# The maxima of the first attention group placed between the steps of the projection ahead of it, with the fixed rows loaded first and the stores held from item 14

**Profiler page.** How to read it: one execution, slowest core, us unless ns; L and a number is a source line. 1 busy time by engine, 2 the same in 40 slices (tenths; PEclk the granted TensorE clock), 3 DMA queues, 4 the chain that set the end, 5 groups by cost and what they waited for, 6 DMA issues and landing times. The chain is left out here.

```text
span 634.2 us, 12003 instructions; the slowest of 8 cores (628.7 to 634.2 us)
## 1 busy us (share of the span) xinstructions
PE 556.5 (88%) x4507; PEld 345.5 (54%) x4507; DVE 440.9 (70%) x1308; ACT 299.4 (47%) x543; POOL 186.0 (29%) x282
## 2 busy tenths in 40 slices
PE   2699769999999999999999999788996398999696
PEld 1477424455555555555565654465654166666474
DVE  4667789999998788787566660265377889972751
ACT  1344314656556666666676567132252033435252
POOL 2576411112041411312211577223375000000233
PEclk9799959999999999999999999598999589999899
DMA  6469969506039565000000000000036520000002
GB/s 149 118 121 162 77 68 55 134 4 132 1 81 203 117 141 127 2 2 2 2 2 2 3 3 2 1 0 0 8 78 167 154 56 4 3 2 5 1 16 61
DMA packets 42826, 35.92 MB, mean 57 GB/s; under 512 B 15260, under 2 KB 40672, under 8 KB 42768
## 3 DMA queue, kind: packets, MB, share of 16 engines
q1 hardware_dynamic: 39367, 33.30, 28.4%
q10 hardware_dynamic: 1865, 1.67, 1.0%
q0 software_dynamic: 1536, 0.17, 0.2%
HBM read 19.13 MB, written 5.43 MB: 39 GB/s over the span
## 5 line engine op out<-in xcount | busy, mean ns | idle before, releaser
L1034 DVE TENSOR_REDUCE full_maxes<-full_pM 116x1 f32<-116x444 f32 (+12 forms) x421 | 221.5, 568 | 53.3 <-PE full_pM L908 29.8
L1023 ACT ACTIVATE full_probs<-full_pS 116x696 f32<-116x696 f32 (+4 forms) x320 | 185.1, 628 | 120.0 <-PE full_pS L951 98.6
L905 PE MATMUL full_pM<-full_k_local,full_q_local 117*116 117x401 bf16 (+10 forms) x352 | 118.3, 347 | 2.2 <-DVE full_maxes L1034 1.4
L967 PE MATMUL full_pO<-full_probs,v_far 116*32 116x348 f32 (+4 forms) x1280 | 107.5, 407 | 0.1
L951 PE MATMUL full_pS<-full_q_local,full_k_local 120*116 120x348 bf16 (+4 forms) x512 | 104.7, 282 | 2.8 <-ACT full_probs L1023 2.2
L905 PEld LDWEIGHTS full_pM<-full_k_local,full_q_local 117*116 117x116 bf16 x352 | 43.8, 129 | 63.3 <-DVE full_maxes L1034 53.6
L951 PEld LDWEIGHTS full_pS<-full_q_local,full_k_local 120*116 120x116 bf16 (+1 forms) x512 | 58.5, 131 | 21.2 <-ACT full_probs L1023 10.8
L1386 ACT ACTIVATE band_probs<-band_pS 128x1024 f32<-128x1024 f32 (+2 forms) x40 | 37.6, 941 | 47.0 <-PE band_pS L1322 46.7
L1397 DVE CUSTOM_DVE_ANT_0 band_pM<-band_pM,mask_q 128x256 f32<-128x256 f32 (+1 forms) x138 | 52.6, 440 | 9.5 <-issue 8.7
L967 PEld LDWEIGHTS full_pO<-full_probs,v_far 116*32 116x32 f32 (+1 forms) x1280 | 25.3, 108 | 31.9 <-issue 26.0
L1321 PE MATMUL band_pS<-mask_k,identb 128*128 128x256 bf16 (+2 forms) x160 | 36.7, 273 | 5.3 <-DMA band_q_op<-band_max_parts 5.3
(11 more groups left out here) (215 smaller groups left out, 893.5 us busy)
## 6 DMA issues: line engine op xcount, KB each, us to landing
full_k_local<-k_parts SPq DMA_DIRECT2D x24, 200.5 KB
full_q_local<-q_parts SPq DMA_DIRECT2D x48, 72.5 KB
band_k_op<-band_parts_apart SPq DMA_DIRECT2D x18, 116.0 KB, 2.3
band_q_op<-proj_b_parts SPq DMA_DIRECT2D x12, 116.0 KB, 2.6
band_q_op<-band_parts_apart SPq DMA_DIRECT2D x12, 116.0 KB, 2.3
k_extra<-proj_a_parts SPq DMA_DIRECT2D x12, 111.0 KB, 8.5
full_k_local<-const_k_fixed SPq DMA_DIRECT2D x4, 300.8 KB
x_mid<-in_L_attn_a_x SPq DMA_DIRECT2D x1, 1160.0 KB
```

The costliest lines, as they stand in the source:

```text
L905: mm = pe.matmul(bank[0:QW, 0:p.width], queries(s, h, p.tile * QW, QW, rows), keys(h, p.key, p.width, rows), start=True, stop=not p.diagonal)
L967: mm = pe.matmul(pO[VW * h:VW * (h + 1), unit.lo:unit.width], v_sb[0:rows, unit.tile, g * HG + h], probs[0:rows, u % 2, h, unit.lo:unit.wi ...
L1023: act.activation(probs[0:rows, u % 2, 2 * pair:2 * pair + 2, unit.lo:unit.width], pS[0:rows, pair, :, unit.lo:unit.width], ACT.Exp).then_i ...
L1034: dve.reduce_max(maxes[:, p.turn, row, p.part:p.part + 1], bank[0:QW, 0:p.width], AX.X).then_inc(ring_read, 1)
```

**Starting point.**

| | before |
|---|---|
| median of 3 runs | 633.73 us (631.41 to 642.42) |
| the profiled execution, own time | 635.99 us |
| its span, slowest core (all cores) | 634.2 us (628.7 to 634.2) |
| PE busy | 556.5 us, 88% |
| DVE busy | 440.9 us, 70% |
| ACT busy | 299.4 us, 47% |
| POOL busy | 186.0 us, 29% |
| DVE reductions of pieces (full_maxes<-full_pM) | 421, mean 568 ns |
| k_extra<-proj_a_parts, issue to landing | 8.5 us, median |

**Task.**

```python
q = (x @ Wq.T).reshape(B, T, 16, 16).transpose(0, 2, 1, 3)   # x is layer-normed
k, v = ...                                                    # the same with Wk, Wv
scores = jnp.einsum('bhqd,bhkd->bhqk', q, k) / 4.0 - dist * slope[h]   # causal
out = jnp.einsum('bhqk,bhkd->bhqd', jax.nn.softmax(scores), v) @ Wo.T
```

**Change tried.** The 20 lead pieces are no longer behind the projection: from chunk index 4 on, one follows each step (item or pair of V tiles) on TensorE and on VectorE. Chunks 4 to 7 have 22 steps; the pieces take the first 20, and the flip and split of the maxima follow the last step. All of them use one bank (the one that later is pO), so each waits for VectorE's read of the one before; pQK gets three banks in place of four to make room. The first piece waits for the operands of items 0, 2 and 4 and for the fixed rows. The masks and fixed rows, loaded behind item 3's stores before, are issued ahead of item 0's. SyncE waits for the maxima before item 14 in place of item 18. POOL clears its maxima tile ahead of its projection work.

```diff
-    pQK = psum("pQK", [P, 4, BANK])
+    pQK = psum("pQK", [P, qk_banks, BANK])          # qk_banks=3 here
...
     def vector(dve, between=lambda step: None):
...
+                between(step_of_item(it))
...
+                between(step_of_pair(c, r))
...
     def tensor(pe, between=lambda step: None):
...
-                wait_past(pe, full_done, it.n - 3)
+                wait_past(pe, full_done, it.n - qk_banks + 1)
...
+                between(step_of_item(it))
...
+                between(step_of_pair(c, r))
...
+LEAD_CHUNK = 4
+LEAD_ITEMS = [0, 2, 4]
...
-        FIRST_HELD = 18
+        FIRST_HELD = 14
...
-        def lead_bank(i):
-            i = i % LEAD_BANKS
-            return pM[:, i] if i < RING_BANKS else pS_banks[i - RING_BANKS]
-
+        lead_bank = pO[:]
         lead_pieces = sorted(PIECES[0], key=lambda p: p.head)
         lead = len(lead_pieces) + 1
+        lead_at = {projection.steps_before(LEAD_CHUNK) + i: (i, p) for i, p in enumerate(lead_pieces)}
+        flip_step = projection.steps - 1
...
-            projection.sync(sp, {3: load_masks}, {FIRST_HELD: lambda: maxima_in_place(0)})
+            projection.sync(sp, {}, {0: load_masks, FIRST_HELD: lambda: maxima_in_place(0)})
...
-            projection.pool(pool)
             pool.memset(power[:], -1.0)
             pool.memset(maxes[:], LOWEST).then_inc(maxes_set, 1)
+            projection.pool(pool)
...
+            def lead_between(step):                      # TensorE
+                if step in lead_at:
+                    at, p = lead_at[step]
+                    if at == 0:
+                        projection.wait_direct(pe, LEAD_ITEMS)
+                        pe.wait_ge(extra_fixed, 32)
+                    wait_past(pe, ring_read, at)
+                    piece_into(lead_bank, p)
+                elif step == flip_step:
+                    flip_maxima(lead_bank, 0)
+
+            pe.wait_ge(ident_loaded, 16)
+            projection.tensor(pe, lead_between)
+            pe.wait_ge(c_loaded, 16 * N_C)
+            pe.wait_ge(filled, 2)
+            projection.wait_psum_read(pe)
             wait_loaded(EXTRA, 0)
-            for at, p in enumerate(lead_pieces):
-                wait_past(pe, ring_read, at - LEAD_BANKS + 1)
-                piece_into(lead_bank(at), p)
-            wait_past(pe, ring_read, lead - LEAD_BANKS)
-            flip_maxima(lead_bank(lead - 1), 0)
...
-            projection.vector(dve)
-            dve.wait_ge(maxes_set, 1)
-            for at, p in enumerate(lead_pieces):
-                piece(lead_bank(at), at, p)
-            finish_maxima(0, lead - 1)
-            take_maxima(lead_bank(lead - 1), 0, lead - 1)
+
+            def lead_between(step):                      # VectorE
+                if step in lead_at:
+                    at, p = lead_at[step]
+                    if at == 0:
+                        dve.wait_ge(maxes_set, 1)
+                    piece(lead_bank, at, p)
+                    if at == len(lead_pieces) - 1:
+                        finish_maxima(0, lead - 1)
+                elif step == flip_step:
+                    take_maxima(lead_bank, 0, lead - 1)
+
+            projection.vector(dve, lead_between)
```

More of the change, by code:

```diff
@@ L55 @@
 Chunk = namedtuple("Chunk", "start width tiles")
-Projection = namedtuple("Projection", "sync pool_first pool vector_first vector scalar tensor wait_stored wait_psum_read wait_done wait_direct wait_values")
+Projection = namedtuple("Projection", "sync pool_first pool vector_first vector scalar tensor wait_stored wait_psum_read wait_done wait_direct wait_values steps_before steps")
 Direct = namedtuple("Direct", "chunks queries keys")
@@ L115, in project @@
 def project(nc, ctx, memory, wait_rows, stage, ident, x_rows, x_tiles, weights, loaded, chunks, first_query, end_key, slots,
-            q_parts, k_parts, v_sb, v_tiles, kept_parts=(), direct=None, order=None):
+            q_parts, k_parts, v_sb, v_tiles, kept_parts=(), direct=None, order=None, qk_banks=4):
     n_rows = max(ch.start + size(ch) for ch in chunks)
@@ L149, in project, with steps_before, step_of_item, step_of_pair @@
     pairs_of = [[r for r, (pc, _) in enumerate(pairs) if pc == c] for c in range(len(chunks))]
+    def steps_before(c):
+        return sum(len(of_chunk[k]) + len(pairs_of[k]) for k in range(c))
+    def step_of_item(it):
+        return steps_before(it.chunk) + of_chunk[it.chunk].index(it)
+    def step_of_pair(c, r):
+        return steps_before(c) + len(of_chunk[c]) + pairs_of[c].index(r)
     def pairs_before(c):
@@ L366, in vector_first, with vector @@
         normal(dve, c)
-    def vector(dve):
+    def vector(dve, between=lambda step: None):
         for c, ch in enumerate(chunks):
@@ L377, in vector @@
                         dve.wait_ge(pool_low_done, on_pool(it.n - 3))
-                dve.tensor_scalar(full[:, it.n % 4, 0:size(ch)], pQK[:, it.n % 4, 0:size(ch)],
+                dve.tensor_scalar(full[:, it.n % 4, 0:size(ch)], pQK[:, it.n % qk_banks, 0:size(ch)],
                                   qk_bias[:, it.which, it.half:it.half + 1], 0.25 if it.which == 0 else 1.0,
                                   ALU.add, ALU.mult).then_inc(full_done, 1)
+                between(step_of_item(it))
             if c + 2 < len(chunks):
@@ L442, in scalar, with tensor @@
                 mid(it)
-    def tensor(pe):
+    def tensor(pe, between=lambda step: None):
         def transpose(c):
@@ L460, in tensor @@
             for it in of_chunk[c]:
-                wait_past(pe, full_done, it.n - 3)
+                wait_past(pe, full_done, it.n - qk_banks + 1)
                 for h in range(CH):
-                    mm = pe.matmul(pQK[:, it.n % 4, 0:size(ch)], w_sb[it.which][:, h, it.half * P:(it.half + 1) * P],
+                    mm = pe.matmul(pQK[:, it.n % qk_banks, 0:size(ch)], w_sb[it.which][:, h, it.half * P:(it.half + 1) * P],
                                    xnT[:, h, ch.start:ch.start + size(ch)], start=(h == 0), stop=(h == CH - 1))
                 mm.then_inc(qk_ready, 1)
+                between(step_of_item(it))
             if c + 1 < len(chunks):
@@ L487, in project @@
     return Projection(sync, pool_first, pool, vector_first, vector, scalar, tensor, wait_stored, wait_psum_read, wait_done,
-                      wait_direct, wait_values)
+                      wait_direct, wait_values, steps_before, steps_before(len(chunks)))
 Turn = namedtuple("Turn", "segment group tile0 tiles")
@@ L709, in project_and_attend_full @@
         pS_banks = [pS[:, i // 2, i % 2] for i in range(4)]
-        def lead_bank(i):
-            i = i % LEAD_BANKS
-            return pM[:, i] if i < RING_BANKS else pS_banks[i - RING_BANKS]
+        lead_bank = pO[:]
         lead_pieces = sorted(PIECES[0], key=lambda p: p.head)
         lead = len(lead_pieces) + 1
+        lead_at = {projection.steps_before(LEAD_CHUNK) + i: (i, p) for i, p in enumerate(lead_pieces)}
+        flip_step = projection.steps - 1
+        assert flip_step > max(lead_at)
         steps = len(UNITS) + 2
@@ L887, in _ @@
         def _(pe):
[L888 to L892, removed]
             def wait_loaded(s, g):
@@ L1838, in project_all @@
                                lambda heads, first, cols: q_extra[:, 0, heads, first - NK:first - NK + cols],
-                               lambda heads, first, cols: k_extra[:, heads, first:first + cols]))
+                               lambda heads, first, cols: k_extra[:, heads, first:first + cols]), qk_banks=3)
         def load_later(sp, loaded):
```

**Outcome.** New time over old: 1.0076, so slower.

The changed kernel takes 638.46 us, median of 6 runs (636.77 to 647.87), beside 633.98 us for the kernel before on the same chips (6 runs, 631.41 to 654.42). The ratio, without disturbed executions, is 1.0076 with a 95% interval of 1.0056 to 1.0095: 0.8% slower.

The account below looks back on a forecast made before the run. It took the DMA chain from maxima through held stores to local loads as the bound: scores 6 us sooner, but 12.5 us more stores, landing near 131 instead of 124.8, about +5 us at the end; likeliest 637 us, range 627 to 645.

Parts of the forecast that it names:

- the chain without slack: SyncE's waits, held stores and k_local/q_local loads before the local pieces; TensorE waited only 0.6 us for q_local.
- the local loads 32.7 us behind the maxima: With ten held stores, the k_local and q_local loads begin near 119 us in place of 112.2.
- the 0.89 MB more: Ten held stores are 2.14 MB against six with 1.25 MB: 12.5 us more DMA time by the same rate.
- the last step of the projection near 78 us: With the lead pieces put into the projection, its last step ends near 78 us instead of 70.
- the first scores near 86: After projection and flip, the scores begin near 86 us, 6 us sooner.
- The step from flip to scores: Between the flip behind the projection and the first scores: 7.1 us, taken from the profile before.
- The step that failed: At the local pieces, TensorE would want k_local and q_local at 119 us and wait some 12 us.
- The landing of the local loads: k_local and q_local, loaded behind the held stores, land near 131 us instead of 124.8.
- a shift of the landing reaches the end: Work behind the local loads is bound by TensorE and VectorE, so their later landing carries to the end, about +5 us.
- the forecast's own shift of +5 us: Later landing of the local loads adds about 5 us at the kernel's end, after small savings.

**Why the prediction was right in time and direction, and where it missed.**

The forecast was 637 us, slightly slower; 638.46 us was measured, and 1.0076 times the kernel before. The main cause is the later hold: ten stores instead of six (2.14 instead of 1.25 MB) wait for the first maxima, and they delay the second turn's maxima and the local loads by more than the moved pieces gain. The forecast had this cause; one wait and several sizes in it were wrong, and in part they cancelled.

- The prediction took the DMA work behind the first maxima as the chain without slack. This held. With the hold put back to six stores, the changed kernel took 628.34 us, 0.9902 of the kernel before; with ten stores held and nothing else changed, the kernel before took 642.58 us, 1.0118 of it. So the hold costs 8 to 10 us, and the rest of the change (pieces between the steps of the projection, masks and fixed rows early) gains about 6.
- It put the local loads 32.7 us behind the maxima. It was 30.2 us, against 20.2 before and 18.9 with six stores in the changed kernel. For the 0.89 MB more it reckoned 12.5 us (at 17.5 us for 1.25 MB, from the DMA share before); measured were 10.0 us against the kernel before, and 11.3 us against the changed kernel with six stores.
- It put the last step of the projection near 78 us and the first scores near 86. The last matmuls for V ended at 77.5 us, the first scores were at 83.2 us. The step from flip to scores took 5.9 us, not 7.1: no store was under way, and the first maxima landed in 1.6 to 1.9 us, against 2.6 to 3.5 us before. With six stores held, and four more sent ahead of the maxima, it took 7.2 us.
- The step that failed is that TensorE would run on until it wants k_local and q_local, and wait some 12 us there. It didn't get that far. POOL issues the maxima of the second turn from 95.4 us, behind the burst of stores; they landed 12.3 to 15.7 us later, against 5.5 to 6.5 us before, and TensorE waited 8.7 us for them from 103.4 us. The prediction counted one user of the DMA engines behind the stores and missed that three 4.5 KB transfers of another queue stood there too and were wanted sooner. The Trainium skill states, in "DMA: Bandwidth & Descriptors" under "Issuing engines are not separate DMA queues", that transfers started by the scalar, sync or gpsimd engine run on the same 16 DMA engines and interleave. The trace agrees that they share them: SyncE's packets alone ran from 97 to 101 us, and those of POOL's transfers came among them only between 101 and 110 us.
- The local loads would have been late as well. TensorE would have met the local pieces some 11.5 us behind 103.4, near 115 us; loads begun at 113.2 us land some 12.0 us later, as before (112.2 to 124.2), near 125 us. Both are estimates from these rows: a wait of 10 us, where 12 were forecast, hidden behind the wait that came first. When the last four stores were kept back until the second maxima were in place, the first wait fell to 0.3 us and 10.4 us came up at the local loads; the kernel took 642.85 us.
- The landing of the local loads was put at 131 us, 6 us later than before. The first local pieces ran at 126.4 us, 2.2 us later than before. The landing before was read as 124.8 us; it was 124.2, as the wait of 0.6 us stands ahead of the start at 124.2.
- That a shift of the landing reaches the end held: from the first local pieces to its end core 0 took 509.9 to 511.4 us in all six kernels measured here. But the forecast's own shift of +5 us on 633.7 gives 639 us, not the 637 that it names as likeliest. So part of the close hit is luck: 131 us was some 5 us too late.
- The clock wasn't in the sum. While TensorE waited the 8.7 us, its granted clock fell from 1.00 to 0.50, and it came back near 118 us. A pair of score matmuls took 0.59 instead of 0.36 us, and the way from the second turn's scores to the first local pieces took 14.3 us instead of 11.5, which is what the changed kernel needed with six stores held and the clock at 1.00. "TensorE: Matmul & The Clock Gate" of the Trainium skill, Part 1, gives the two states as 1.2 GHz for an idle and 2.4 GHz for a busy array. The rows agree: 1.00 was granted ahead of the wait, and 0.50 from 109 to 118 us, when TensorE had been idle since 103.4 us.
- The prediction has no term for the masks and fixed rows that are now loaded first. The gain hangs on them: with six stores held but these rows issued late again, TensorE waited 11.1 us for the first piece's operands and the kernel took 641.92 us instead of 628.34.

Open: the metric takes the slowest of eight cores, and the mechanism above is read on core 0. The eight cores waited between 4.3 and 8.8 us for the second maxima. What the early rows or the three banks of pQK do by themselves was not run. In the run with six stores held and the masks and fixed rows late, core 0 also lost about 3 us between the local pieces and the next layer, which wasn't followed up.

**What to carry to other kernels.**

When a wait in a queue is moved, add up everything that must pass the DMA engines between the event waited for and the next use, from every queue, small transfers too: holding transfers back while the engines idle only moves a burst to where something is waiting. An earlier start is worth what the next link of the chain can take, so check that link's slack first (here 0.6 us at the local loads). If pieces move ahead in an in-order queue, their operands must move ahead too, or the queue stops for them.

**What the runs showed of the hardware.**

- The time to land of the same three 4.5 KB transfers, issued by POOL, grew with the stores queued by SyncE: 1.6 to 1.9 us with none, 3.0 to 7.3 us when issued some 12 us behind the start of six stores (1.25 to 1.43 MB), 12.3 to 15.7 us when issued 12 us behind the start of ten (2.14 MB).
- Stores with rows of 464 and 696 bytes: 0.89 MB more took 10.0 to 11.3 us, some 79 to 89 GB/s, while the loads of k_local and q_local moved 213 GB/s (118 to 124 us of the change).
- After a wait of 8.7 us TensorE ran at a granted clock of 0.50 until 118 us, which cost some 2.8 us more; after one of 11.1 us a group of four matmuls of the projection took 2.53 us instead of 1.33, at 0.50.
